# Last layer of a sparse graph network: own shares taken along with the list products, seven slots a row, four lists a pair

## The diff under test

The own share of each row (`s` plus its bias) and the update's part of the own features with its bias are now made together, 2 x 128 columns a block, and stored in `E2`, a wide matrix beside the entries of the block: 193 columns of entries, 128 of own shares, 128 of the update. The product of `M` with `E2` then brings a list place's own share along (`ownL`), and VectorE adds it to the gathered rows, where TensorE did this before; for the first pair TensorE makes it in a product of its own. The bank that holds a pair's own shares also holds the update's part, to which TensorE adds the aggregates. A row has seven slots instead of eight (the eighth place of `T8` holds the diagonal), and a pair four lists instead of three. The second pair's list is made behind the third layer, not in it. `M` has ten places in turn instead of 22.

```diff
@@ -31,11 +31,15 @@
 TAIL1 = 6
-TOP = 8
-CAP = 3
+TOP = 7
+CAP = 4
 EDGE = 2 * 64 + 65
+LISTED = EDGE + 128
+EW = LISTED + 128
 GROUPS2 = [(0, 4), (4, 4), (8, 4), (12, 4), (16, 3), (19, 2), (21, 1)]
 QUEUE3 = 6
+MSLOTS = 10
+SUMS = 7 - CAP
 LEAD3 = 3
@@ -136,10 +140,10 @@
         hwu = sb("hwu", [P, NB, W2])
-        edges = sb("edges", [P, NB, EDGE])
-
-        T9 = sb("T9", [P, NB, TOP + 1])
-        T8, diag = T9[:, :, 0:TOP], T9[:, :, TOP]
+        edges = sb("edges", [P, NB, 2 * SEGS * 8])
+        lrow = sb("lrow", [P, NB])
+
+        T8, diag = sb("T8", [P, NB, 8]), sb("diag", [P, NB])
         IX = sb("IX", [P, NB, TOP], I32)
@@ -176,20 +180,20 @@
         xcT = sb("xcT", [P, 2, BANK], life=life)
-        zsb = sb("zsb", [P, 2, BANK], life=life)
         V64 = sb("V64", [P, 2, SEGS * 8], life=life)
         I64 = sb("I64", [P, 2, SEGS * 8], U32, life=life)
-        pos8 = sb("pos8", [P, 2, TOP], U32, life=life)
+        pos8 = sb("pos8", [P, 2, 8], U32, life=life)
         j64 = sb("j64", [P, SEGS * 8], life=life)
...
         w2T_s = accT[:, 0, 0:D]
+        zsb = xcT
 
...
         life = ExitStack()
-        pd3 = sb("pd3", [P, NB, 2 * D], life=life)
+        pd3 = sb("pd3", [P, NB, D], life=life)
         x3T = sb("x3T", [P, NB, P], life=life)
@@ -202,12 +206,14 @@
         A = sb("A", [P, CAP, 2 * P], life=life)
-        used = NB * 3 * D + QUEUE3 * (TOP + 1) * D + 2 * CAP * D + 2 * D + 2 * CAP * D + 4 * P + 10 * D + CAP * 2 * P
-        beyond_ring = sb("beyond_ring", [P, RING * N + N - used], life=life)
+
+
+        E2 = sb("E2", [P, NB, EW], life=life)
         more = sb("more", [P, 2, NB, SEGS * 8], life=life)
-        M = sb("M", [P, NB, CAP * P], life=life)
+        M = sb("M", [P, MSLOTS, CAP * P], life=life)
         Mh = sb("Mh", [P, 2, CAP * P], life=life)
         listed = sb("listed", [P, CAP, EDGE], life=life)
+        ownL = sb("ownL", [P, 2, CAP, D], life=life)
         entry, erow = sb("entry", [P, 11, CAP, 2], life=life), sb("erow", [P, 11, CAP], life=life)
@@ -251,7 +257,7 @@
         prj = ps[:, 7 * BANK:8 * BANK]
-        list_bank = ps[:, 6 * BANK + BANK // 2:8 * BANK].rearrange("p (k e) -> p k e", e=BANK // 2)
+        list_bank = ps[:, (8 - CAP) * BANK:8 * BANK].rearrange("p (k e) -> p k e", e=BANK)
         threes = [(q, min(3, GP - q)) for q in range(0, GP, 3)]
@@ -288,7 +294,7 @@
         v_rank, v_M, v_list, v_A, v_win, v_x3 = sem("v_rank"), sem("v_M"), sem("v_list"), sem("v_A"), sem("v_win"), sem("v_x3")
-        v_h, v_out, v_s, v_pre, v_agg = sem("v_h"), sem("v_out"), sem("v_s"), sem("v_pre"), sem("v_agg")
+        v_h, v_out, v_s, v_pre, v_agg, v_opre = sem("v_h"), sem("v_out"), sem("v_s"), sem("v_pre"), sem("v_agg"), sem("v_opre")
         o_look, o_ix, o_g = sem("o_look"), sem("o_ix"), sem("o_g")
@@ -891,9 +897,9 @@
             pool.wait_ge(v_set, 1)
-            pool.iota(edges[:, 0:NB:2, EDGE - 1], pattern=[[0, NG3]], base=0, channel_multiplier=1,
+            pool.iota(lrow[:, 0:NB:2], pattern=[[0, NG3]], base=0, channel_multiplier=1,
                       allow_small_or_imprecise_dtypes=True).then_inc(k_set, 1)
-            pool.iota(edges[:, 1:NB:2, EDGE - 1], pattern=[[0, NG3]], base=P, channel_multiplier=1,
+            pool.iota(lrow[:, 1:NB:2], pattern=[[0, NG3]], base=P, channel_multiplier=1,
                       allow_small_or_imprecise_dtypes=True).then_inc(k_set, 1)
@@ -965,7 +971,7 @@
                 if g:
-                    pool.wait_ge(p_opre, g)
+                    pool.wait_ge(v_opre, g)
                 all_begun(NB + (2 * TOP + CAP) * g)
@@ -1138,22 +1144,20 @@
             def messages_listed(g):
-                act.wait_ge(p_opre, g + 1)
-                if g >= 2:
-                    act.wait_ge(p_sums, g - 1)
-                act.activation(msgo[:, g % 2, :, :], bank(4, 0, CAP * D).rearrange("p (k d) -> p k d", d=D), ACT.Gelu).then_inc(c_msgo, 1)
+                act.wait_ge(v_opre, g + 1)
+                act.activation(msgo[:, g % 2, :, :], msgo[:, g % 2, :, :], ACT.Gelu).then_inc(c_msgo, 1)
 
...
                     act.wait_ge(p_nf, g - 1)
-                act.activation(aggS[:, g % 2, 0:P + rn(2 * g + 1)], bank(5, 0, P + rn(2 * g + 1)), ACT.Copy).then_inc(c_aggS, 1)
+                act.activation(aggS[:, g % 2, 0:P + rn(2 * g + 1)], bank(SUMS, 0, P + rn(2 * g + 1)), ACT.Copy).then_inc(c_aggS, 1)
 
...
                     act.wait_ge(v_h, g)
-                act.activation(hh[:, :, :], bank(3, 0, 2 * D).rearrange("p (b d) -> p b d", d=D), ACT.Gelu).then_inc(c_h, 1)
+                act.activation(hh[:, :, :], bank(g % 3).rearrange("p (b w) -> p b w", w=2 * D)[:, :, D:2 * D], ACT.Gelu).then_inc(c_h, 1)
 
@@ -1351,17 +1355,17 @@
                     pe.wait_ge(v_list, g)
+                w = LISTED if g else EDGE
                 for k in range(CAP):
...
                         n = 2 * g + i
-                        last = mm(pe, list_bank[:, k, 0:EDGE], M[0:rn(n), n, k * P:(k + 1) * P], edges[0:rn(n), n, :], i == 0, i == 1)
+                        last = mm(pe, list_bank[:, k, 0:w], M[0:rn(n), n % MSLOTS, k * P:(k + 1) * P], E2[0:rn(n), n, 0:w], i == 0, i == 1)
                 last.then_inc(p_list, 1)
...
                     lists(0)
-                    lists(1)
                 pe.wait_ge(v_x3, g + 1)
@@ -1380,30 +1384,26 @@
                 for i, n in enumerate(blocks_of(q)):
-                    last = mm(pe, bank(6 + q % 2, i * D, D)[0:rn(n), :], x3T[:, n, 0:rn(n)], w3c[:, D:2 * D], True, True)
+                    last = mm(pe, bank(4 + q % 2 * 2 + i // 2, i % 2 * 2 * D, 2 * D)[0:rn(n), :], x3T[:, n, 0:rn(n)], w3c[:, D:3 * D], True, True)
                 last.then_inc(p_pr, 1)
...
 
-                if g >= 2:
-                    pe.wait_ge(v_pre, 2 * g - 2)
+                if g >= 3:
+                    pe.wait_ge(c_h, g - 2)
                 if g < NG3 - 1:
-                    last = mm(pe, bank(g % 2, 0, 2 * D), ident[:, :], pd3[:, 2 * g:2 * g + 2, D:2 * D], True, True)
+                    last = mm(pe, bank(g % 3), ident[:, :], E2[:, 2 * g:2 * g + 2, EDGE:EW], True, True)
                 else:
...
                         n = 2 * g + i
-                        last = mm(pe, bank(g % 2, i * D, D)[0:rn(n), :], ident[0:rn(n), 0:rn(n)], pd3[0:rn(n), n, D:2 * D], True, True)
+                        last = mm(pe, bank(g % 3, i * 2 * D, 2 * D)[0:rn(n), :], ident[0:rn(n), 0:rn(n)], E2[0:rn(n), n, EDGE:EW], i == 0, True)
                 last.then_inc(p_pr, 1)
 
-            def listed_before_gelu(g):
-                pe.wait_ge(s_go[g % 2], 16 * CAP * (g // 2 + 1))
-                if g:
-                    pe.wait_ge(c_msgo, g)
-                mm(pe, bank(4, 0, CAP * D), ident[:, :], Go[:, g % 2, :, :].rearrange("p k d -> p (k d)"), True, False)
+            def own_shares_listed():
+
                 for k in range(CAP):
-                    for i in range(2):
-                        n = 2 * g + i
-                        last = mm(pe, bank(4, k * D, D), M[0:rn(n), n, k * P:(k + 1) * P], pd3[0:rn(n), n, D:2 * D], False, i == 1)
+                    for n in range(2):
+                        last = mm(pe, bank(3, k * D, D), M[:, n, k * P:(k + 1) * P], E2[:, n, EDGE:LISTED], n == 0, n == 1)
                 last.then_inc(p_opre, 1)
@@ -1413,26 +1413,19 @@
                 for k in range(CAP):
-                    last = mm(pe, bank(5, 0, P + r), msgo[:, g % 2, k, :], A[:, k, 0:P + r], k == 0, False)
+                    last = mm(pe, bank(SUMS, 0, P + r), msgo[:, g % 2, k, :], A[:, k, 0:P + r], k == 0, False)
                 last.then_inc(p_sums, 1)
...
                 pe.wait_ge(v_agg, n + 1)
-                mm(pe, bank(5, n % 2 * P, r), agg[0:r, n % 2, :], ident[0:r, 0:r], False, n % 2 == 1).then_inc(p_agg, 1)
+                mm(pe, bank(SUMS, n % 2 * P, r), agg[0:r, n % 2, :], ident[0:r, 0:r], False, n % 2 == 1).then_inc(p_agg, 1)
 
             def new_features(g):
-                if g:
-                    pe.wait_ge(c_h, g)
-                mm(pe, bank(3, 0, 2 * D).rearrange("p (q w) -> p q w", w=D), ones[0:1, :],
-                   b3_b[0:1, D:2 * D].unsqueeze(1).broadcast_to([1, 2, D]), True, False)
-                for i in range(2):
-                    n = 2 * g + i
-                    mm(pe, bank(3, i * D, D)[0:rn(n), :], x3T[:, n, 0:rn(n)], w3c[:, 2 * D:3 * D], False, False)
                 pe.wait_ge(c_aggS, g + 1)
...
                     n = 2 * g + i
-                    at = bank(3, i * D, D)[0:rn(n), :]
+                    at = bank(g % 3, (2 * i + 1) * D, D)[0:rn(n), :]
                     last = mm(pe, at, aggS[:, g % 2, i * P:i * P + rn(n)], u2T_s[:, :], False, True)
@@ -1440,8 +1433,9 @@
             own_shares(1)
+            own_shares_listed()
+            lists(1)
             for g in range(NG3):
-                listed_before_gelu(g)
                 if g + 2 < NG3:
@@ -1464,7 +1458,8 @@
             dve.memset(edges[:, :, :], 0.0)
-            dve.memset(T9[:, :, :], 0.0)
```

(47 more changed lines are left out.)

## What the kernel has to compute

```python
def _L3_gnn_ref(node_feats, adj, msg_w, msg_b, upd_w, upd_b, ln_w, ln_b):
    D = node_feats.shape[-1]                                  # 128
    s = node_feats @ msg_w[:, :D].T
    d = node_feats @ msg_w[:, D:].T
    messages = gelu(s[:, None, :] + d[None, :, :] + msg_b)    # exact gelu, per edge (i, j)
    aggregated = einsum('ijd,ij->id', messages, adj)
    combined = concatenate([node_feats, aggregated], axis=-1)
    new_feats = combined @ upd_w.T + upd_b
    h = gelu(new_feats) + node_feats
    return layernorm(h) * ln_w + ln_b

x = layernorm(x + _L0_gnn_ref(x, adj, adj, W, a))             # adj: [2708, 2708], x: [2708, 128]
x = layernorm(x + _L1_gnn_ref(x, adj, W, b))
x = layernorm(x + _L2_gnn_ref(x, adj, W, a))
x = layernorm(x + _L3_gnn_ref(x, adj, msg_w, msg_b, upd_w, upd_b, ln_w, ln_b))
```

## Where the time went without the edit

| what | value |
|---|---|
| time, median of 3 runs | 793.22 us (789.28 to 795.66) |
| profiled execution | 788.67 us, span 786.9 us |
| TensorE busy, share of the span | 471.5 us, 60% |
| VectorE busy | 485.9 us, 62% |
| ScalarE busy | 303.0 us, 39% |
| GpSimd busy | 390.3 us, 50% |
| slot gathers of the last layer (L915, G) | 176, 173.5 us busy |
| list gathers of the last layer (L915, Go) | 33, 35.1 us busy |
| first list gather of the last layer | 457.20 us after the start |

### Profiler output for the unedited kernel

The page is one execution under the profiler, slowest core; times in us unless marked ns, Lnnn a source line. Parts: engine busy times, 40 slices in busy tenths (PEclk is TensorE's granted clock), DMA queues, the critical chain, the costliest instruction groups (busy, mean ns, idle before and its releaser), DMA issues.

```text
span 786.9 us, 7109 instructions
## 1 busy us (share of the span) xinstructions
PE 471.5 (60%) x2125; PEld 293.0 (37%) x2125; DVE 485.9 (62%) x1534; ACT 303.0 (39%) x362; POOL 390.3 (50%) x510
## 2 busy tenths in 40 slices
PE   5221129999699999799964671505651653474242
PEld 4121023444245654444554560304431442343131
DVE  3419209999846549940437737538777759737753
ACT  2565364559514322997450311212212212311331
POOL 6305403776740307730006557775776767767730
PEclk9555556999879999899987685756656665675655
DMA  8999963999930104995011321121221112212200
GB/s 335 344 423 416 395 192 141 390 410 394 364 138 1 71 7 171 347 423 206 15 40 54 88 55 46 47 57 40 51 55 45 51 50 50 54 43 54 53 12 7
DMA packets 33565, 120.74 MB, mean 153 GB/s; under 512 B 8887, under 2 KB 20085, under 8 KB 24501
## 3 DMA queue, kind: packets, MB, share of 16 engines
q1 hardware_dynamic: 22992, 81.00, 26.6%
q0 software_dynamic: 10528, 39.23, 16.0%
HBM read 114.66 MB, written 5.55 MB: 153 GB/s over the span
## 4 chain that ended last, share of the span: by engine, by line
PE 43%; DVE 21%; DMA 11%; issue 7%; ACT 7%; another core or an unknown queue 6%; SPq 3%; POOL 2%; POOLq 0%; ACTq 0%
PE ps L116 41%; DMA ring<-in_adjT_dram 9%; DVE agg L1809 5%; DVE G L1806 3%; ACT G L1138 2%; SPq L831 2%; POOL G L915 2%; DVE G L1800 2%; DVE st L1733 1%; ACT binT L997 1%; DVE t L1751 1%; DVE yo L1760 1%; DMA xT_s<-in_xT_dram 1%; PE ps L1254 1%
## 5 line engine op out<-in xcount | busy, mean ns | idle before, releaser
L915 POOL DMA_INDIRECT G<-near,IX x176 | 173.5, 986 | 64.5 <-issue 48.5
L116 PE MATMUL ps<-ring,hwu 128*128 128x512 f32 (+3 forms) x264 | 115.2, 590 | 1.0 <-ACT hwu L1006 1.0
L116 PE MATMUL ps<-ring,xT_s 128*128 128x512 f32 (+2 forms) x264 | 110.7, 564 | 4.1 <-DMA ring<-in_adjT_dram 4.1
L116 PE MATMUL ps<-ident,agg 128*128 128x128 f32 (+1 forms) x44 | 15.2, 440 | 160.0 <-DVE agg L1809 133.4
L1503 DVE FIND_INDEX8 I<-V,rows 128x8 uint32<-128x340 f32 (+2 forms) x176 | 88.2, 504 | 0.0
L1513 DVE MAX8 V<-rows 128x8 f32<-128x340 f32 (+2 forms) x176 | 85.6, 497 | 0.8
L116 PEld LDWEIGHTS ps<-ring,hwu 128*128 128x128 f32 (+1 forms) x264 | 51.3, 204 | 64.8 <-issue 63.5
L116 PEld LDWEIGHTS ps<-ident,agg 128*128 128x128 f32 (+1 forms) x44 | 9.6, 272 | 168.2 <-DVE agg L1809 140.6
L997 ACT ACTIVATE binT<-ring 128x2708 bf16<-128x2708 f32 (+1 forms) x22 | 53.9, 2457 | 42.3 <-DMA ring<-in_adjT_dram 42.3
L1013 ACT ACTIVATE binT<-ring 128x2708 bf16<-128x2708 f32 (+1 forms) x22 | 54.0, 2456 | 36.7 <-PE ps L116 27.4
L938 POOL DMA_DIRECT2D rows<-in_adj_dram x18 | 10.8, 600 | 113.6 <-DVE I L1503 113.6
(11 more groups left out here) (250 smaller groups left out, 915.3 us busy)
## 6 DMA issues: line engine op xcount, KB each, us to landing
ring<-in_adjT_dram SPq DMA_DIRECT2D x48, 1354.0 KB, 15.8
rows<-in_adj_dram POOLq DMA_DIRECT2D x17, 1354.0 KB, 9.5
rows<-in_adj_dram SPq DMA_DIRECT2D x4, 1354.0 KB, 23.7
G<-near,IX POOLq DMA_INDIRECT x176
xT_s<-in_xT_dram SPq DMA_DIRECT2D x1, 1354.0 KB, 6.6
near<-hwu SPq DMA_DIRECT2D x1, 1344.0 KB
out_dram<-yo SPq DMA_DIRECT2D x21, 64.0 KB
near2f<-hwu SPq DMA_DIRECT2D x5, 256.0 KB
```

What stands on the lines that cost most here:

```text
L116: return pe.matmul(dst, lhsT, rhs, start=start, stop=stop, skip_group_check=True)
L915: pool.indirect_dma_start(out=dst, out_offset=None, in_=table, in_offset=bass.IndirectOffsetOnAxis(ap=index, axis=0), engine_sem=o_g).then ...
```

## On the chip

The edit saved 3.4% of the run time.

The kernel after took 766.23 us, median of four runs (762.49 to 769.44), beside 791.25 us before. The ratio is 0.9655, with a 95% interval of 0.96 to 0.9711: 25 us less.

A forecast was written before the change was run, and what follows sets the result against it. The prediction took GpSimd's gathers to bound the kernel from the last layer's first gather on. Its terms, -29 for ten pairs, +3 for the start and +5 for late signals, gave -21 us, or 772 us, between 759 and 788.

The forecast's parts named there:

- GpSimd bounds the last layer: From the last layer's first gather on, GpSimd sets the pace; the first pair took 25.76 us, the next seven 27.4 us each.
- a gather costs 1.25 us: Last layer: each list or slot gather takes 1.25 us from start to start, and a pair has one fewer.
- GpSimd's waits for TensorE go: Last layer: GpSimd no longer waits for TensorE's pre-sums of the lists, 3.05 us in the pair shown.
- TensorE's late signals: On the chain before the list messages, 9.04 us in which TensorE's signal was late, expected to go.
- 24.5 us for a round: Last layer: a pair after the change takes 25.76 - 1.25 = 24.5 us on GpSimd.
- 23 us of VectorE's work in a round: Last layer: VectorE's work a round rises from 21.0 to 23 us, still under GpSimd's 24.5 us.
- 3 us for the slower start of the layer: Start of the last layer: wider own parts (some 3 us) and the second pair's list (about 6), counted as 3 us.
- 5 us for late signals of TensorE in the rounds: Last layer's rounds: TensorE's late signals still hold some through the aggregates; 5 us kept for them.
- ten rounds: Last layer: ten pairs fall from 274 to 245 us, 29 us at most.
- The way to the other side: Last layer: VectorE's added work and TensorE's late signal in series, 28 us a round, about 802 us; chance of slower 0.07.

## Looking back

### Why the prediction was right, and which of its terms were off

**The main cause.** The change takes 25 us off because the nine rounds between the second and the last of the 11 pairs of the last layer went from 27.57 us to 25.35 us each, 19.9 us together, and GpSimd's gathers bound what is left of a round. Two things made them shorter: TensorE's pre-sums are no longer between the gathered list rows and the gelu, and a pair has 18 gathers instead of 19. That the gathers bound the changed kernel was shown by two gathers more a pair in it (with one message column more): they cost 28.5 us on the same chip, 790.93 us for 762.44 us, 2.86 us a round.

In the times neither half did anything that shows: with the own shares moved but eight slots and three lists the ratio to before was 0.995 (0.99 to 1.0), with seven slots and four lists but the pre-sums on TensorE it was 1.0066 (0.9994 to 1.0138), and with both 0.9655 (0.96 to 0.9711). In the traces each half did shorten the rounds. With the own shares moved alone they took 26.3 us on average, once one wait of GpSimd of 13.22 us is counted as the usual 0.8 us. With the slots and lists alone the last six rounds before the last pair took 26.7 us each, for 27.6 us in the same rounds before; one wait of 15.46 us came ahead of them. So the two halves need not be together for the rounds to be shorter. In the traced run of each half the one long wait took back about what the shorter rounds gave. Whether it stood in the other runs too, and why the changed kernel has none in its rounds, was not found.

**Step by step.**

- The forecast said that GpSimd bounds the last layer and that a gather costs 1.25 us. Right for the kernel after: the chain in the steady rounds is gather, 0.30 us, gather. For the kernel before it was half of the truth: 19 gathers need about 26 us, and the loop of VectorE, TensorE and ScalarE held rounds at 27.57 us; GpSimd had 2% of the chain that ended last, VectorE 21%. With seven slots and four lists alone that loop still held the rounds at 26.7 us, with waits of 2.5 to 3.1 us of GpSimd ahead of most of them, where 18 gathers need 25.4 us in the changed kernel.
- It said that GpSimd's waits for TensorE go when VectorE adds the own shares. Right: from the third pair's list on the wait before a pair's first list gather is 0.80 us, and no row names TensorE. The chain that ended last, over the last layer, had 13.5% of its time in pieces of the kind that the forecast read as TensorE's late signals (five of 6.9 to 12.3 us), and has 2.8% after.
- It said 24.5 us for a round. Measured 25.35 to 25.5 us; this term was off by 0.9 to 1.0 us, 8 us over nine rounds. It was taken from the first pair of before, in which one gather, beside a multiplication of messages on VectorE, lasted 1.43 us instead of 0.94 us. In most rounds after two gathers meet such a multiplication and last 1.99 and 1.43 us. The second of them was in the forecast; the 1.05 us of the first is about what it missed. Where neither was so long the round took 24.29 us (694.46 to 718.75 us).
- It counted 23 us of VectorE's work in a round, under GpSimd's. Measured 22.0 us (a round of 25.50 us less a wait of 3.51 us for gathered rows). Right in kind, 1 us too high.
- It gave 3 us for the slower start of the layer. The first pair took 30.99 us, 5.2 us more than before, with a wait of 7.61 us of GpSimd for VectorE, which in turn had waited 9.43 us for TensorE's product of the second pair's list. With that list made in the third layer again the first pair took 24.2 us, so the wait is the price of the late list: 6.8 us in this trace and, in a second trace of the same kernel, where the first pair took 27.96 us, 3.7 us. The first list gather also came 2.4 us later, but in that second trace it came at 451.62 us, 5.6 us earlier than before, so that part is not the change's.
- It kept 5 us for late signals of TensorE in the rounds. In the two traces of the changed kernel no such signal made GpSimd wait in the rounds; the one that did, 9.4 us on the chain that ended last, lies in the first pair and is the wait for the second pair's list.
- It counted ten rounds, the first pair among them, and nothing behind the last. The end of the layer, from the last pair's first list gather on, also became 7.5 us shorter, 48.35 us for 55.8 us. With the own shares moved alone it took 48.24 us, with the slots and lists alone 56.46 us, so this part goes with the own shares. A version of the kernel before with only a third buffer for the gathered list rows had 49.87 us, so it is not theirs alone.
- The sum was -21 us, 772 us; measured -25 us. By the two profiled spans it was -19.8 us: the rounds were forecast 8 us too good, the first pair 3.5 us and the start of the layer 2.4 us, and the 5 us in reserve and the 7.5 us at the end made up for nearly all of it. The medians differ by 5 us more than the spans, by the spread of the runs. The mechanism held for the kernel after; that the total came within 6 us of the measured time is in part luck, as its terms missed in both directions.
- The way to the other side, rounds of 28 us in which VectorE's added work and TensorE's late signals come in series, did not come: VectorE has 3.5 us to spare in each round.

**What stays open.** In four traces of other versions of the kernel GpSimd had one wait of 10 to 17 us in the last layer (13.22, 15.46, 16.53 and 10.38 us), behind a signal of TensorE or of an engine that had waited for TensorE, and in the chain of before such a signal was 12.34 us late. One of these versions, the changed kernel with its second list made early, ran once in 760 us and three times in 774 to 777 us, so such a wait may come and go in one and the same kernel. By the ratios 0.995 and 0.9655 the version with the own shares moved alone was 23 us behind the changed kernel; the wait makes 12 us of it and rounds 1.0 us longer some 10 us. Neither trace of the changed kernel has a wait of GpSimd over 7.61 us in the layer, though the first has a signal some 11 us late near its end, where GpSimd's longest wait was 1.32 us:

```profile
715.35 0.80 PE L120 MATMUL ps<-ident,agg 128*128 128x128 f32 x2 [4.68 <-DVE agg L1822]
...
727.05 1.87 DVE L1822 TENSOR_REDUCE agg<-G 128x128 f32<-128x1024 f32 x1 [2.92 <-remote]
```

What makes such a signal late was not found, nor whether its place in the changed kernel is due to the arrangement. So it is not settled how much of the 25 us comes from shorter work in each half and how much from such a wait not falling on GpSimd's gathers.

### What to carry to other kernels

A half of a change whose time doesn't move may still have done its work: here each half measured within 1% of before, and both together 3.5% under it, while the traces show shorter rounds in each half and one wait of 13 or 15 us that took the gain back. Compare the rounds, and not only the total, before a half is dropped, and test the halves together. Take a round's length from a stretch where the other engines are as busy as they will be, since the first round of a stage can be the lucky one. And for each list or table that is moved behind a stage, read what waits for its first use; here the first pair became 3.7 and 6.8 us longer by it.

### What the runs showed of the hardware

The length of a gather on GpSimd depends on what VectorE does beside it. The timeline of the changed kernel, GpSimd and VectorE, in one round:

```profile
596.23 0.94 POOL L921 DMA_INDIRECT Go<-near,IO  x1 [0.30 <-issue]
...
597.90 1.21 DVE L1819 TENSOR_TENSOR G<-G,T 128x1024 f32<-128x1024 f32 x1
597.94 1.99 POOL L921 DMA_INDIRECT G<-near,IX  x1 [0.77 <-issue]
...
602.53 0.41 DVE L1709 TENSOR_TENSOR Mh<-listed,ecol 128x256 f32<-128x256 f32 x1
602.73 1.02 POOL L921 DMA_INDIRECT G<-near,IX  x1 [0.30 <-issue]
...
612.66 1.22 DVE L1819 TENSOR_TENSOR G<-G,T 128x1024 f32<-128x1024 f32 x1
613.26 1.43 POOL L921 DMA_INDIRECT G<-near,IX  x1 [0.30 <-issue]
...
617.99 0.94 POOL L921 DMA_INDIRECT Go<-near,IO  x1 [0.80 <-DMA G<-near,IX]
618.12 0.43 DVE L1754 TENSOR_TENSOR t<-t,lnw_b 128x256 f32<-128x256 f32 x1
```

The multiplication, with both inputs in SBUF, starts 0.04 us before the gather and ends at 599.11 us; the gather ends at 599.93 us, 0.82 us behind it, and takes 1.05 us longer than its neighbour of 0.94 us. The second multiplication of the round, at 612.66 us, ends 0.62 us into a gather of 1.43 us that started at 613.26 us, and this gather ends 0.81 us behind it. Six rounds in a row, from 515.93 us to 669.00 us, have this pair of lengths (1.98 to 2.00 and 1.43 to 1.45 us). The comparison at 602.53 us, also with both inputs in SBUF, ends at 602.94 us, and the gather that began beside it ends 0.81 us later. The end of the gather goes with the end of VectorE's instruction: of the 31 gathers of 1.02 us or more in this layer, 29 began while a VectorE instruction with two inputs in SBUF was under way, and 28 of these ended 0.81 to 0.83 us behind it. In the second trace of the same kernel it was 27 of 29. A gather that had begun first was not held up, as the one at 617.99 us, 0.13 us ahead of a multiplication. Some that began within the first 0.1 us of VectorE's instruction were not either. The additions of own shares (L1813), which read one input from PSUM, left the gathers that began beside them at 0.94 to 0.95 us. The Trainium skill, page "SBUF — State Buffer", section "Who interferes with whom", states that a VectorE instruction with two SBUF inputs contends with a GpSimd instruction that reads SBUF, since its second input comes through the shared read interface. A gather takes its row numbers (`IX`, `IO`) from SBUF. By that rule, the trace agrees, with 1.99 and 1.43 us for 0.94 us. No run here took the multiplication away, so that it is the cause was not tested.
